# Last stage of a recurrent block with a gated FFN on eight cores: operand placement, load times, buffer counts, store queue and PSUM banks changed

### Which function is being tuned?

```python
# x: (16, 2048, 1024) f32; d_inner 2048, d_state 16, hidden 3072
xn = layernorm(x)
xp = xn @ in_proj_w.T + in_proj_b
x1, x2 = split(xp, 2)
u = silu(causal_conv4(x1) + conv_b)
h_t = dA * h_(t-1) + dB * u_t ;  y_t = sum_n h_t * C      # per channel, 16 states
s = (y * silu(x2)) @ out_proj_w.T + out_proj_b            # 2048 -> 1024
g = silu((silu(xn @ wg.T) * (xn @ wu.T)) @ wd.T)          # 1024 -> 3072 -> 1024
out = x + s * g
```

### What was edited?

`wout` and the tiles of `xg_dr` get places by block of `xnt`: `wout` in the columns of the tokens of blocks `nb` 0 and 1, tile slots 0 and 1 in those of `nb` 2 and 3, slot 2 in `wd`. `wout` is loaded by the GpSimd queue between the slabs of `nb` 2, tile 0 after the up matmuls of `nb` 2, tile 1 after those of `nb` 3, tile 2 after the last `f2`. There are seven slots for `x` (three in `xo`, four in `hid`) and six for `g` (two in `cb2`, four in `wsl`). The stores of `g_dr` and of the output are issued by ScalarE, in program order after its evictions; the sync engine keeps the loads. The matmuls of `e` go round four PSUM banks in place of two.

```diff
 NE = 24
+NXO = 7
+NGI = 6
 PACK = (("b1s", 32), ("convws", 64), ("cns", 8), ("ktab", NE))
 PARM = (("al1", 256), ("ld1", 256), ("b1p", 256), ("c1p", 256))
 PBF = (("idbs", 128), ("tmask", 128), ("ones", 128))
...
         gst = sbuf(eb, "gst", [128, 4 * 512], BF16)
         bob = sbuf(eb, "bob", [128, 1024], F32)
         xo = sbuf(eb, "xo", [128, 3 * 1024], F32)
-        gin = wsl[:, 0:3072]
         eac = sbuf(eb, "eac", [128, 2 * 512], F32)
         eb.close()
...
         bfs = columns(pbf, PBF)
         idm = bfs["idbs"]
         cns = packed["cns"]
-        wout = xnt[:, 0:16384]
-        def xgc(s):
-            return xnt[:, 16384 + 8192 * (s % 2):16384 + 8192 * (s % 2 + 1)]
+        def wout(k):
+            lo = TOK * (k // 2) + 1024 * (k % 2)
+            return xnt[:, lo:lo + 1024]
+        def xgc(s, k):
+            lo = TOK * (k // 2) + 2048 + 1024 * (s % 3) + 512 * (k % 2)
+            return wd[:, 512 * k:512 * (k + 1)] if s % 3 == 2 else xnt[:, lo:lo + 512]
+        def xo_of(q):
+            k = q % NXO
+            return xo[:, 1024 * k:1024 * (k + 1)] if k < 3 else hid[:, 2048 * (k - 3):2048 * (k - 2)].bitcast(F32)
+        def gin_of(q):
+            k = q % NGI
+            return cb2[:, 1024 * k:1024 * (k + 1)] if k < 2 else wsl[:, 1024 * (k - 2):1024 * (k - 1)]
+        def e_bank(n):
+            return (ps_y[0], ps_y[1], ps_g[0], ps_g[1])[n % 4]
         def slab(w):
             return wsl[:, 1024 * (w % 4):1024 * (w % 4 + 1)]
...
             e.dma_start(out=bob[:], in_=bout[0:1, :].partition_broadcast(128)).then_inc(bob_in, 16)
             def load_xgc(s):
-                if s >= 2:
-                    e.wait_ge(gemm_done, no["e", 4 * (s - 2) + 3, 1] + 1)
-                e.dma_start(out=xgc(s).rearrange("p (k t) -> p k t", k=NI),
-                            in_=xg_dr[:, :, 512 * s:512 * (s + 1)].rearrange("k p t -> p k t")).then_inc(xgc_in[s % 2], 16)
+                if s >= 3:
+                    e.wait_ge(gemm_done, no["e", 4 * (s - 3) + 3, 1] + 1)
+                part = xg_dr[:, :, 512 * s:512 * (s + 1)]
+                if s % 3 == 2:
+                    to = wd[:, 0:512 * NI].rearrange("p (k t) -> p k t", k=NI)
+                    for h in range(2):
+                        e.dma_start(out=to[:, 8 * h:8 * h + 8, :],
+                                    in_=part[8 * h:8 * h + 8].rearrange("k p t -> p k t")).then_inc(xgc_in[2], 16)
+                else:
+                    lo = 2048 + 1024 * (s % 3)
+                    to = xnt[:, :].rearrange("p (k t) -> p k t", k=NK)
+                    for h in range(2):
+                        e.dma_start(out=to[:, :, lo + 512 * h:lo + 512 * (h + 1)],
+                                    in_=part.rearrange("(k h) p t -> h p k t", h=2)[h]).then_inc(xgc_in[s % 3], 16)
             def load_xo(q):
-                if q >= 3:
-                    e.wait_ge(y_out[q % 3], 64 * (q // 3))
+                if q >= NXO:
+                    e.wait_ge(y_out[q % NXO], 64 * (q // NXO))
                 for r in range(4):
-                    e.dma_start(out=xo[32 * r:32 * r + 32, 1024 * (q % 3):1024 * (q % 3 + 1)],
-                                in_=x_rows[4 * q + r]).then_inc(xo_in[q % 3], 16)
+                    e.dma_start(out=xo_of(q)[32 * r:32 * r + 32, :], in_=x_rows[4 * q + r]).then_inc(xo_in[q % NXO], 16)
             def load_gin(q):
-                if q >= 3:
-                    e.wait_ge(eg_done, 2 * (q - 2))
-                e.dma_start(out=gin[:, 1024 * (q % 3):1024 * (q % 3 + 1)], in_=g_dr[q]).then_inc(gin_in[q % 3], 16)
-            for nb in range(NB):
-                if nb == NB - 1:
-                    for k in range(4):
-                        e.wait_ge(g_out[k], 16 * 4 * nb)
-                    e.wait_ge(gemm_done, no["up", nb, NH - 1, 1] + 1)
-                    load_xgc(0)
-                    load_xgc(1)
-                    for q in range(3):
-                        load_xo(q)
-                        load_gin(q)
-                for tt in range(8):
-                    for half in range(2):
-                        k = 2 * tt + half
-                        e.wait_ge(act_evac, taken["f2", nb, tt, half])
-                        e.dma_start(out=g_dr[8 * nb + tt, :, 512 * half:512 * (half + 1)],
-                                    in_=gst[:, 512 * (k % 4):512 * (k % 4 + 1)]).then_inc(g_out[k % 4], 16)
+                if q >= NGI:
+                    e.wait_ge(eg_done, 2 * (q - NGI + 1))
+                e.dma_start(out=gin_of(q), in_=g_dr[q]).then_inc(gin_in[q % NGI], 16)
+            for q in range(3):
+                load_xo(q)
+            e.wait_ge(gemm_done, no["up", NB - 2, NH - 1, 1] + 1)
+            load_xgc(0)
+            for k in range(4):
+                e.wait_ge(g_out[k], 16 * 4)
+            for q in range(2):
+                load_gin(q)
+            e.wait_ge(gemm_done, no["up", NB - 1, NH - 1, 1] + 1)
+            load_xgc(1)
+            for q in range(2, NGI):
+                load_gin(q)
+            e.wait_ge(gemm_done, no["f2", NB - 1, 7, 1] + 1)
+            for q in range(3, NXO):
+                load_xo(q)
+            load_xgc(2)
             for k in range(4):
                 e.wait_ge(g_out[k], 16 * 4 * NB)
             for q in range(NQ):
-                e.wait_ge(ex_done, 2 * (q + 1))
-                for r in range(4):
-                    e.dma_start(out=out_rows[4 * q + r],
-                                in_=xo[32 * r:32 * r + 32, 1024 * (q % 3):1024 * (q % 3 + 1)]).then_inc(y_out[q % 3], 16)
-                if q % 4 == 3 and q // 4 + 2 < NP:
-                    load_xgc(q // 4 + 2)
-                if q + 3 < NQ:
-                    load_xo(q + 3)
-                    load_gin(q + 3)
-            for k in range(3):
-                e.wait_ge(y_out[k], 64 * len(range(k, NQ, 3)))
+                if q + NGI < NQ:
+                    load_gin(q + NGI)
+                if q + NXO < NQ:
+                    load_xo(q + NXO)
+                if q % 4 == 3 and q // 4 + 3 < NP:
+                    load_xgc(q // 4 + 3)
+            for k in range(NXO):
+                e.wait_ge(y_out[k], 64 * len(range(k, NQ, NXO)))
         def gpsimd_program(e):
             def load_slab(w):
...
             for k in range(NH):
                 e.dma_start(out=wd[:, 1024 * k:1024 * (k + 1)], in_=wdt[k]).then_inc(wd_in, 16)
                 load_slab(first + 4 + k)
+            third = slab_no["gate", 2, 4]
             for w in range(first + 4 + NH, len(slabs)):
                 load_slab(w)
-            e.wait_ge(gemm_done, no["up", NB - 1, NH - 1, 1] + 1)
-            for k in range(NI):
-                e.dma_start(out=wout[:, 1024 * k:1024 * (k + 1)], in_=woutt[k]).then_inc(wo_in, 16)
+                k, r = divmod(w - third, 2)
+                if r == 0 and 0 <= k < NI:
+                    e.wait_ge(gemm_done, no["up", 1, NH - 1, 1] + 1)
+                    e.dma_start(out=wout(k), in_=woutt[k]).then_inc(wo_in, 16)
         def tensor_program(e):
             def bank_free(key):
...
             for q in range(NQ):
                 s, r = divmod(q, 4)
                 if r == 0:
-                    e.wait_ge(xgc_in[s % 2], 16 * (s // 2 + 1))
+                    e.wait_ge(xgc_in[s % 3], 32 * (s // 3 + 1))
                 for half in range(2):
-                    ps = bank_free(("e", q, half))
+                    n = 2 * q + half
+                    if n < 2:
+                        e.wait_ge(ring_act, len(rtaken))
+                    elif n < 4:
+                        e.wait_ge(act_evac, taken["f2", NB - 1, 7, n - 2])
+                    else:
+                        e.wait_ge(dve_evac, taken["e", (n - 4) // 2, n % 2])
                     for k in range(NI):
-                        ins = e.matmul(ps[:, :], xgc(s)[:, 512 * k + 128 * r:512 * k + 128 * (r + 1)],
-                                       wout[:, 1024 * k + 512 * half:1024 * k + 512 * (half + 1)],
+                        ins = e.matmul(e_bank(n)[:, :], xgc(s, k)[:, 128 * r:128 * (r + 1)],
+                                       wout(k)[:, 512 * half:512 * (half + 1)],
                                        start=(k == 0), stop=(k == NI - 1))
                     ins.then_inc(gemm_done, 1)
...
                             e.wait_ge(g_out[k % 4], 16 * (4 * nb + k // 4))
                         e.activation(gst[:, 512 * (k % 4):512 * (k % 4 + 1)], ps, AF.Silu,
                                      scale=cns[:, 2:3]).then_inc(act_evac, 1)
+                        e.wait_ge(act_evac, taken["f2", nb, tt, half])
+                        e.dma_start(out=g_dr[8 * nb + tt, :, 512 * half:512 * (half + 1)],
+                                    in_=gst[:, 512 * (k % 4):512 * (k % 4 + 1)]).then_inc(g_out[k % 4], 16)
+            for q in range(NQ):
+                e.wait_ge(ex_done, 2 * (q + 1))
+                for r in range(4):
```

(22 more changed lines are left out.)

### Where does the old version spend its time?

How to read it: one execution, slowest core, us unless ns; L and a number is a source line. 1 busy time by engine, 2 the same in 40 slices (tenths; PEclk the granted TensorE clock), 3 DMA queues, 4 the chain that set the end, 5 groups by cost and what they waited for, 6 DMA issues and landing times.

```text
span 2191.1 us, 41020 instructions; the slowest of 8 cores (2179.3 to 2191.1 us)
## 1 busy us (share of the span) xinstructions
PE 2032.5 (93%) x16512; PEld 994.4 (45%) x16512; DVE 922.7 (42%) x816; ACT 575.9 (26%) x855; POOL 139.7 (6%) x268
## 2 busy tenths in 40 slices
PE   2579999999999997899999999999999997799898
PEld 1345555555555553344444444444444443344333
DVE  6757777777777777322101220022101220045455
ACT  3444444444444443212112221112112220100000
POOL 0000000000000000121001110011001111000000
PEclk8789999999999998999999999999999999899988
DMA  9611111111111111595304551255304558247776
GB/s 217 160 38 35 34 39 38 35 39 54 34 39 38 34 39 45 105 151 82 54 27 70 77 77 32 42 77 77 61 27 63 77 77 160 68 129 205 221 210 198
DMA packets 92297, 180.05 MB, mean 82 GB/s; under 512 B 12626, under 2 KB 39506, under 8 KB 89938
## 3 DMA queue, kind: packets, MB, share of 16 engines
q0 software_dynamic: 38016, 69.22, 21.9%
q1 hardware_dynamic: 54100, 108.22, 17.0%
HBM read 201.51 MB, written 45.09 MB: 113 GB/s over the span
## 4 chain that ended last, share of the span: by engine, by line
PE 80%; DMA 7%; SPq 5%; DVE 3%; issue 3%; ACT 2%; DVEq 0%; ACTq 0%; POOL 0%; POOLq 0%
PE ps_g L589 30%; PE ps_g L460 20%; PE ps_g L599 14%; PE ps_y L497 5%; DMA out<-xo 3%; SPq L364 3%; PE ps_g L612 3%; DMA wsl<-g_dr 2%; PE ps_y L542 2%; PE ps_t L477 2%; PE ps_y L535 2%; PE ps_y L491 2%; SPq L393 1%; ACT xnt L673 1%; DMA xin<-x 1%
## 5 line engine op out<-in xcount | busy, mean ns | idle before, releaser
L589 PE MATMUL ps_g<-xnt,wsl 128*128 128x512 bf16 x3072 | 666.0, 380 | 6.8 <-DMA wsl<-wgr 5.2
L460 PE MATMUL ps_g<-xnt,wsl 128*128 128x512 bf16 x2048 | 490.1, 386 | 13.6 <-ACT xnt L673 10.3
L888 DVE SCALAR_TENSOR_TENSOR hid<-ps_g,pack_sb,gat 128x512 bf16<-128x512 f32 x192 | 144.1, 751 | 774.0 <-PE ps_g L589 774.0
L589 PEld LDWEIGHTS ps_g<-xnt,wsl 128*128 128x128 bf16 x3072 | 300.8, 98 | 371.1 <-issue 10.9
L768 DVE TENSOR_TENSOR tsb<-ps_t,pbf_sb 128x2048 bf16<-128x2048 f32 x128 | 293.1, 2290 | 196.7 <-PE ps_t L477 195.4
L599 PE MATMUL ps_g<-wd,hid 128*128 128x512 bf16 x1536 | 334.9, 381 | 29.7 <-ACT gst L712 25.0
L460 PEld LDWEIGHTS ps_g<-xnt,wsl 128*128 128x128 bf16 x2048 | 191.5, 99 | 225.0 <-issue 39.1
L703 ACT ACTIVATE gat<-ps_g,pack_sb 128x512 bf16<-128x512 f32 x192 | 132.0, 688 | 526.5 <-PE ps_g L589 526.5
L612 PE MATMUL ps_g<-xnt 128*128 128x512 bf16 x1024 | 234.8, 394 | 21.1 <-DVE eac L900 21.1
L599 PEld LDWEIGHTS ps_g<-wd,hid 128*128 128x128 bf16 x1536 | 150.6, 98 | 214.0 <-issue 35.4
L612 PEld LDWEIGHTS ps_g<-xnt 128*128 128x128 bf16 x1024 | 102.7, 101 | 152.9 <-issue 40.8
(11 more groups left out here) (57 smaller groups left out, 952.4 us busy)
## 6 DMA issues: line engine op xcount, KB each, us to landing
wsl<-wgr POOLq DMA_DIRECT2D x96, 256.0 KB, 4.1
wsl<-wur POOLq DMA_DIRECT2D x96, 256.0 KB, 4.0
xin<-x SPq DMA_DIRECT2D x128, 128.0 KB, 4.2
xg_dr<-yt SPq DMA_DIRECT2D x16, 1024.0 KB, 3.9
xnt<-xg_dr SPq DMA_DIRECT2D x8, 2048.0 KB, 13.3
xo<-x SPq DMA_DIRECT2D x128, 128.0 KB, 3.3
out<-xo SPq DMA_DIRECT2D x128, 128.0 KB, 3.0
wsl<-winr POOLq DMA_DIRECT2D x32, 256.0 KB, 4.1
```

The costliest lines, as they stand in the source:

```text
L460: ins = e.matmul(ps[:, :], w[:, 128 * k:128 * (k + 1)], xnt[:, TOK * k + 512 * p:TOK * k + 512 * (p + 1)], start=(k == 0), stop=(k == NK - 1))
L589: ins = e.matmul(ps[:, :], w[:, 128 * k:128 * (k + 1)], xnt[:, lo:lo + 512], start=(k == 0), stop=(k == NK - 1))
L888: e.scalar_tensor_tensor(hid[:, 1024 * mh + 512 * p:1024 * mh + 512 * (p + 1)], ps_g[no[key] % 2][:, :], cns[:, 2:3], gat[:, lo:lo + 512], ...
```

### How fast was the old version?

| | |
|---|---|
| time, median of 3 runs | 2196.99 us (2194.03 to 2198.82) |
| the profiled execution's own time | 2192.98 us |
| its span, slowest core | 2191.1 us |
| spans of the eight cores | 2179.3 to 2191.1 us |
| granted TensorE clock, mean of each core | 0.969 to 0.976 of full |
| PE busy | 2032.5 us, 93% of the span |
| DVE busy | 922.7 us, 42% |
| ACT busy | 575.9 us, 26% |
| DMA moved | 180.05 MB, mean 82 GB/s |
| last stage's matmuls (L612), starts | 1928.8 to 2184.3 us |

### Did it help?

Change in run time: -2.8%.

The kernel after the change takes 2136.07 us (median; 2134.38 us is the lowest), against 2197.9 us for the kernel before in the same comparison. The ratio is 0.9722, with a 95% interval of 0.9700 to 0.9744. Both come from runs of the two kernels side by side. In one execution of each, the cores of one die showed a lower granted clock and took longer; every ratio in this document leaves such executions out, while these two medians include them (without them they are 2196.99 and 2135.54 us). The execution profiled has a span of 2132.5 us on its slowest core (core 2).

A forecast was written before the change was run, and what follows sets the result against it. TensorE was taken to bound the kernel; removing 29 us in the last down projection and 35 us in stage e, with 5 us of new costs, gave 2197 - 64 + 5 = 2138 us, range 2129 to 2158 us.

The forecast's parts named there:

- TensorE bounds both stretches, and its pace at the full clock is the floor: Last down projection and stage e: at 0.2156 us a matmul, 384 take 82.8 us and 1024 take 220.8 us.
- The last down projection loses 29 us to stores behind loads, in full DMA engines: Last down projection, 112 us: 25.0 us wait on ScalarE, its buffer not yet stored, and clock 0.88; 29 us removable.
- The last stage loses 35 us to tiles of g behind stores, and the change removes it: Stage e, 256 us: 21.1 us of waits on VectorE, idle for g loaded behind stores, and clock 0.94; 35 us removable.
- Deep slots ride over the rest: Stage e: deeper slots let VectorE follow and cover part of the denser DMA traffic; 4 us of waits and clock remain.
- Traffic in the last stage, share 0.82 on average and 0.93 in the middle, with 4 us of waits and clock: Stage e: same traffic in 220.8 us gives DMA share about 0.82, middle 0.93 at some 266 GB/s; 4 us charged.
- wout among the slabs costs 1 us: Block 2 slabs: wout loaded among them at DMA share 0.47, slabs landing in 4.1 us with over 10 us lead; 1 us charged.
- The sum, -64 and +5: Whole kernel: 29 + 35 = 64 us removed, 5 us of new costs added, 2197 to 2138 us.
- The way to a slower kernel, DMA engines saturated by two unordered queues: Stage e: late tiles throughout, clock below 0.88, stage 294 us, kernel 2211 us; chance of slower 0.03.

### Why was the prediction right?

The kernel went from 2197.9 to 2136.07 us; 2138 us had been forecast, with a range of 2129 to 2158 us. The main cause is that TensorE no longer waits in the last two stretches: for a buffer that could not be stored, in the last down projection (112.1 to 84.4 us), and for late tiles of `g`, in the last stage (255.5 to 220.8 us), which came late because one queue waited for the landing of its own newest store before it loaded further. The steps of the prediction:

**TensorE bounds both stretches, and its pace at the full clock is the floor: right.** 384 matmuls of the last down projection had been put at 82.8 us and 1024 of the last stage at 220.8 us. They took 83.04 and 221 us, without a gap and with a granted clock of 1.00; on all eight cores the last stage took 221 us.

**The last down projection loses 29 us to stores behind loads, in full DMA engines: right in size and place (27.7 us; a wait of 1.2 us on VectorE that was counted in stays), and removing either of two parts is enough.** With only the stores of `g_dr` moved to ScalarE in the old kernel, that stretch took 83 us in place of 112, although the DMA engines were as loaded and the sync queue was stuck for over 34 us on one load. With the stores left in the sync queue but `wout` and the first tiles loaded early, it took 83 us too. The stall needed both a blocked queue and the store in it. Moving the stores alone brought 0.95% of the time (ratio 0.9905), because the last stage then took 265 us in place of 256 on the slowest core; why is open.

**The last stage loses 35 us to tiles of g behind stores, and the change removes it: right in size (34.7 us), and this is the larger part; the mechanism is more exact than was said.** The number of queues is not the cost. In each round of the kernel before, the sync engine stored a tile, waited for that store to land so as to load `x` into its slot, and only then could load `g`: 110.7 us in 29 waits, and 8.3 us a round on average against 6.9 us of TensorE. The rounds without a transfer of 2 MB took 6.8 us, those with one 8 to 10 and those after one 11 to 13 us; the landing of a store behind such a transfer is what ran over, and the queue had no slack to make it up. With the output stores put back in the sync queue and all other parts of the change kept, the last stage took 241 us and the kernel 2159.74 us. With the same single queue and the same 2 MB transfers, and each load of `x` issued two tiles later, so that its store has landed, it took 221 us and the kernel 2137.51 us. So the wait for the queue's own newest store is the cause, shown by a run; that the 2 MB transfers lengthen it is read from timelines alone. The changed kernel still waits 75.4 us for stores in the sync queue, at no cost, since another engine issues them.

**Deep slots ride over the rest: half right.** With stores from ScalarE but three and three slots the last stage took 231 us on the slowest core, where the slots are worth 10 us; on four of the eight cores it took 221 us without them. They do not replace the separation of stores and waiting loads: with seven and six slots and the old order it was 241 us (mean of eight cores 234), with three and three 250 us.

**Traffic in the last stage, share 0.82 on average and 0.93 in the middle, with 4 us of waits and clock: the shares were right, the 4 us were not there.** The scaling from the shares of before gave 0.82, and 0.82 was measured; the busiest 50 us show 0.92 at 270 GB/s. VectorE waited for no transfer in it and TensorE for nothing. With seven and six slots, DMA engines busy for nine tenths of the time were not a cost.

**wout among the slabs costs 1 us: wrong place, size off.** The slabs of block 2 cost no wait on the profiled core. The new cost sits at the start of the FFN, where the first three tiles of `x` (12 loads) now compete with the slabs and `wd`: the stretch from the first gate to the last up matmul grew by 2.4 us on the mean of eight cores. In a run with these loads moved behind the up matmuls of block 2, 0.5 us of it was left.

**The sum, -64 and +5: closer than its terms.** Between the two profiled executions the two stretches gave 62.4 us and the rest cost 3.8, 3.0 of it at the start of the FFN: 58.6 us, where 59 had been forecast. The gain was put 1.6 us too high and the new costs 1.2 us too high, and that these cancel is luck. By the medians the gain is 61.8 us, since the profiled execution of the kernel before was 5 us faster than its median and that of the kernel after 2 us.

**The way to a slower kernel, DMA engines saturated by two unordered queues: it did not happen.** The share rose to 0.92 at most, with no wait.

The four PSUM banks, to which the prediction gave no term, brought nothing that can be seen: with two banks the last stage has no wait of TensorE on VectorE and the same length.

### What carries over to other kernels?

A queue that stores a tile and then waits for that store, to refill its slot, adds a landing to every round, and everything behind it in the queue pays, with seven slots as with three. Here the rounds with short landings just kept TensorE's pace (6.8 us against 6.9), and those right after a transfer of 2 MB in the same queue did not (11 to 13 us). Look in the trace for waits of the issuing engine on its own latest transfer, and either move the store to another engine's queue or issue the refill some rounds later; both took the same 2136 to 2138 us here.

A stall that has two necessary parts (here a blocked queue, and a store behind it) goes away with either, so a change that removes both gets the gain once. And a load that is moved earlier should go to a moment when the DMA engines are idle: "early" at the start of the FFN cost 2.4 us, some 660 us later 0.5 us.

### What did the runs show of the hardware?

With loads of `x` queued behind two tiles of 2 MB, and `wout` (4 MB) moving in another queue, a single issue on the sync queue took up to 34.16 us, where the usual one takes about 0.4 us. The queue of ScalarE issued in 0.33 us in the same moments and its transfers landed in 9.1 us or less. So one issuing engine can be blocked while another's transfers pass.

At a mean DMA share of 0.92 and 270 GB/s on one core, with all eight cores at the same work, tiles still came in time with six and seven slots; a load of `x` (128 KB) landed in 4.9 us (median, into `hid`) and 5.4 us (into `xo`) against 3.1 us in the kernel before.
